# Routing in one go, an up product further on, a copy behind two silus, and three first products on ScalarE: a fused attention and mixture-of-experts kernel

## The chip, the cores and the metric

One Trainium2 chip, one of its cores. The metric is the device time of one launch in microseconds (us); lower is better. The kernel before has a median of 960.25 us over 3 runs (957.25 to 960.66).

## The reference

The input is x with 16 sequences of 512 tokens and 256 channels, all in float32. Each sequence goes through two layers with a residual sum around each:

```python
x = x + attn(layernorm(x))
x = x + ffn(layernorm(x))

# attn: token shift, three products, a running recurrence over the tokens, one product
k, v, r = mix(x, xx, time_mix_*) @ Wk, Wv, Wr
return (sigmoid(r) * wkv(w, time_first, k, v)) @ Wo

# ffn: depthwise convolution and pointwise product, routing, 8 experts, feed-forward
x1 = x + silu(conv(x) @ pw_w + pw_b)
logits = x1 @ router_w + router_b
top_v, top_i = top_k(logits, 2)
rw = sum(one_hot(top_i, 8) * softmax(top_v))        # [token, 8], two entries not zero
ye = silu(einsum('bsd,eod->bseo', x1, expert_w) + expert_b)
combined = einsum('bse,bseo->bso', rw, ye)
h = rmsnorm(x1 + combined @ out_w + out_b, norm_w)
return h + gelu(h @ ff_down_w + ff_down_b) @ ff_up_w + ff_up_b
```

All eight experts are computed for all tokens and weighted with `rw`, which is zero for six of them.

## The kernel before

Every engine runs its own program, written out by hand as a function `body(g, f, b, a, n)`, and the order inside each body is the order on that engine. The five arguments are five sequences at different stages of a pipeline: n = g + 4 is in its first layer norm and token shift, a = g + 3 in the attention products, b = g + 2 in the output product, second layer norm and convolution, f = g + 1 in pointwise product, routing and experts, and g in the last products, norm and feed-forward. `schedule` writes out the bodies at the start and at the end and loops over those in the middle. `on(seq)` says whether a stage has a sequence at all. Below, "body i" is the one in which f = i; bodies 0 to 12 have all of f, b, a and n, body 13 lacks n, body 14 lacks a as well, and body 15 lacks b.

Each instruction raises a semaphore. `Signal.at(seq, n)` is the value that it has after n rises in sequence seq, and the engines wait on such values.

TensorE's body (L450): products for k, v and r of sequence a with pieces of g's work between them, the pointwise product, the turn of `hh`, the down product, the output product (`project`, L521), then routing (L676 to L684) and the experts. The experts are 16 groups: 4 token tiles of 128 tokens with 4 groups each, i = 4t + grp. A group is 7 matmuls of 512 columns (two experts of 256), in one of two PSUM banks, `pe[:, i % 2]`, so that group i waits until silu i - 2 has read its bank (L459). Between them lie the up product (`feed_up`, L556), the turn of `xn1` (`turn_front`, L509), the turn of `xn2`, the transposes of a combined tile (`turn_combined`, L468) and the output product of the experts (`mix_out`, L489).

ScalarE's body (L727): near the end of the stages before, it casts `x1` to `x1h` (L952), loads the gelu table, makes `ffg`, `ffs` and `ffh` (L960 to L963), copies `x2` to `x2t` (L969), loads the silu table (L970) and makes silus 0 and 1. Then comes the tanh of `gap` (L976), which gives the weights of the two chosen experts, then silus with one normalised tile of `xa` between each two (L751, `normalise_front`), and so on. Silu i writes `ye[:, i % 8]`.

VectorE's body (L1074): scans and sums of the attention, `x1` and `x1l` (L1283, L1289), the statistics of the next sequence (L1167), then routing: `lg` is read from PSUM (L1318), the largest is found (`largest`, `ranked`, `first_of`, `select`), masked (L1343), and the same is done again for the second; `gap` (L1351) is the difference of the two largest. Between these small steps there are steps of the attention's recurrence (`wkv_step`), the low half of the feed-forward (L1331) and the two residual sums (`residual`, L1122). When the tanh is there, `rw` is made (L1361 to L1367), and each token tile is combined: expert 0 with L1381, experts 1 to 7 with L1385, in place in `comb`.

GpSimd's body turns the statistics into `rstd1` and `shift1` (L387 to L405), which `normalise_front` waits for.

The lines that the change touches most:

```python
act.copy(x2t[:], x2[:]).then_inc(x2t_ready.sem, 1)      # L969
act.preload_act_table_set("silu_and_others")            # L970
silus(0, (0, 1))                                        # L971
```

Of the kernel before, what the change touches and what calls it, by code (L numbers as in the profile page):

```python
# [47 lines left out]
def build(nc, x, vecs, w_attn, w_pw, w_router, w_expert, w_out, w_down, w_up, b_rows, b_down, norm_w, out):  # L48
# [11 lines left out]
    with ExitStack() as ctx:  # L60
# [176 lines left out]
        tanh_ready = sig("tanh_ready", 1)  # L237
        expert_done = sig("expert_done", NT * NG)
        ye_ready = sig("ye_ready", NT * NG)
        combined = sig("combined", NT * NE)  # L240
        t3_done = sig("t3_done", NT)
        combt_ready = sig("combt_ready", NT)
        moe_done = sig("moe_done", 2)
# [19 lines left out]
        EARLY_CONST = 5  # L263
        BIAS_CONST = 6
        DVE_CONST = BIAS_CONST + 3

        def on(seq):

# [167 lines left out]
        def _(te):  # L436
# [13 lines left out]
            def body(g, f, b, a, n):  # L450
# [16 lines left out]

                def turn_combined(seq, t):  # L468

                    te.wait_ge(combined.sem, combined.at(seq, NE * (t + 1)))  # L470


                    if t < 2:
                        if on(n):
                            te.wait_ge(xt1_ready.sem, xt1_ready.at(n, t + 1))
                        if on(g):
                            te.wait_ge(ffg_ready.sem, ffg_ready.at(g))
                        if t == 1 and on(b):
                            te.wait_ge(xt2_ready.sem, xt2_ready.at(b, 2))
                    else:  # L480
                        te.wait_ge(combt_ready.sem, combt_ready.at(seq, t - 1))
                        if on(seq + 1):
                            te.wait_ge(xt2_ready.sem, xt2_ready.at(seq + 1, t - 1))
                    for h in range(H):
                        mm = nc.tensor.transpose(pt[:, t % 2, h * P:(h + 1) * P], comb[:, t, h * P:(h + 1) * P],  # L485
                                                 ident[:])
                    mm.then_inc(t3_done.sem, 1)
# [177 lines left out]
                if on(f):  # L665
# [17 lines left out]
                            mm = nc.tensor.matmul(dst, x1l[:, h, tok], wrh[:, h, :], start=False, stop=h == H - 1)  # L683
                    mm.then_inc(routed.sem, 1)  # L684
                    experts(0)
                if on(g):
                    feed_up()
                if on(f):
                    experts(1, (0, 1, 2))
                if on(n):  # L690
                    turn_front()
                if on(f):
# [29 lines left out]
        def _(act):  # L722
# [4 lines left out]
            def body(g, f, b, a, n):  # L727
# [32 lines left out]
                def silus(t, groups):  # L760
                    for grp in groups:
                        i = t * NG + grp
                        act.wait_ge(expert_done.sem, expert_done.at(f, i + 1))

                        if combined.rises(f, EPG * (i + 1 - NY)):
                            act.wait_ge(combined.sem, combined.at(f, EPG * (i + 1 - NY)))
                        act.activation(ye[:, i % NY, :], pe[:, i % 2, :], ACT.Silu,  # L767
                                       scale=1.0 / WSCALE).then_inc(ye_ready.sem, 1)

                def copy_combined(seq, t):  # L770
                    act.wait_ge(t3_done.sem, t3_done.at(seq, t + 1))
# [181 lines left out]
                if on(g):  # L953
# [8 lines left out]
                    act.copy(ffs[:], ffg[:]).then_inc(ffh_ready.sem, 1)  # L962
                    act.copy(ffh[0:HID, :], ffg[0:HID, :]).then_inc(ffh_ready.sem, 1)  # L963
                if on(f):

                    act.wait_ge(x2_ready.sem, x2_ready.at(f))
                    if on(g):
                        act.wait_ge(xh_ready.sem, xh_ready.at(g))
                    act.copy(x2t[:], x2[:]).then_inc(x2t_ready.sem, 1)  # L969
                    act.preload_act_table_set("silu_and_others")  # L970
                    silus(0, (0, 1))  # L971

                    act.wait_ge(route.sem, route.at(f, 1))
                    if on(g):
                        act.wait_ge(route.sem, route.at(g))
                    act.activation(th[:], gap[:], ACT.Tanh, scale=0.5 / WSCALE).then_inc(tanh_ready.sem, 1)  # L976
                    for i in range(2, 6):
                        silus(i // NG, (i % NG,))
                        if on(n):
                            normalise_front((i - 2,))  # L980
                    silus(1, (2,))
                if on(n):
                    copy_front()
                if on(f):
                    silus(1, (3,))
                    if on(n):
                        fade(0, 0)
                    copy_combined(f, 0)
                    silus(2, (0,))
                    if on(n):  # L990
                        fade(0, 1)
                    for i in range(1, NG + 1):
                        silus(2 + i // NG, (i % NG,))
                        if on(b):
                            normalise_proj((i - 1,))
                    silus(3, (1,))
                if on(b):
                    copy_proj()
# [27 lines left out]
        def _(dve):  # L1026
# [47 lines left out]
            def body(g, f, b, a, n):  # L1074
# [219 lines left out]
                if on(f):  # L1294
# [21 lines left out]
                    if on(g):  # L1316
                        dve.wait_ge(route.sem, route.at(g))
                    v.tensor_copy(lg[:], pk[:, 0, 0:NT * NE].rearrange("p (t e) -> p t e", e=NE)).then_inc(logits_read.sem, 1)  # L1318
                if on(a):
                    wkv_step(2)  # L1320
                if on(f):
                    dve.wait_ge(logits_read.sem, logits_read.at(f))
                    largest(0, lg)
                if on(a):
                    wkv_step(3)
                if on(f):
                    ranked(0, lg)
                if on(g):

                    dve.wait_ge(ffh_ready.sem, ffh_ready.at(g, 1))  # L1330
                    v.tensor_tensor(ffs[HID:], ffg[HID:], ffs[HID:], ALU.subtract).then_inc(ffl_ready.sem, 1)  # L1331
                if on(f):
                    first_of(0)
                if on(b):
                    residual(0)
                if on(f):
                    select(0)
                if on(b):
                    residual(1)
                if on(f):  # L1340

                    dve.wait_ge(picks.sem, picks.at(f, 5))
                    v.scalar_tensor_tensor(out=lg2[:], in0=sel[:, 0], scalar=NEG_INF, in1=lg[:], op0=ALU.mult,  # L1343
                                           op1=ALU.add).then_inc(picks.sem, 1)
                if on(a):
                    wkv_step(4)
                if on(f):
                    dve.wait_ge(picks.sem, picks.at(f, 6))
                    largest(1, lg2)
                    dve.wait_ge(picks.sem, picks.at(f, 7))  # L1350
# [1 line left out]
                    ranked(1, lg2)  # L1352
                    first_of(1)
                    select(1)
                if on(f):

                    dve.wait_ge(tanh_ready.sem, tanh_ready.at(f))
                    if on(g):
                        dve.wait_ge(combined.sem, combined.at(g))
                    for j, s in ((0, 0.5), (1, -0.5)):  # L1360
                        v.tensor_scalar(w12[:, j, :], th[:], s, 0.5, ALU.mult, ALU.add).then_inc(route.sem, 1)  # L1361
                    dve.wait_ge(picks.sem, picks.at(f))
# [7 lines left out]
                    for t in range(NT):  # L1370
                        for grp in range(NG):
                            i = t * NG + grp
                            dve.wait_ge(ye_ready.sem, ye_ready.at(f, i + 1))
                            for k in range(EPG):
                                e = grp * EPG + k
                                src = ye[:, i % NY, k * C:(k + 1) * C]
                                if e == 0:

                                    if on(g):
                                        dve.wait_ge(t3_done.sem, t3_done.at(g, t + 1))  # L1380
                                    v.tensor_scalar(comb[:, t, :], src, rw[:, t, 0:1], None,  # L1381
                                                    ALU.mult).then_inc(combined.sem, 1)
                                else:
                                    dve.wait_ge(combined.sem, combined.at(f, t * NE + e))
                                    v.scalar_tensor_tensor(out=comb[:, t, :], in0=src, scalar=rw[:, t, e:e + 1],  # L1385
                                                           in1=comb[:, t, :], op0=ALU.mult,
                                                           op1=ALU.add).then_inc(combined.sem, 1)
# [5 lines left out]
                                convolve(b)  # L1393
                            if is_last(f) and i == 14:
                                scale_h(0, f)
                            if on(g) and i == 4:
                                last_sum()
                            if on(n) and i == 12:
                                mix(n, 0, xk)
# [42 lines left out]
```

## Time and profile before

| | |
|---|---|
| median of 3 runs | 960.25 us (957.25 to 960.66) |
| the profiled execution | 956.83 us, of which 955.0 us span |
| mean granted TensorE clock | 0.981 |
| busy: TensorE, VectorE, ScalarE, GpSimd | 875.7, 854.5, 722.0, 224.2 us |

The span runs from the first to the last instruction of one execution; the time of the execution also holds what lies around it. Busy times are shares of the span; places in the trace are us from its start. A group of instructions is named by its line, its engine, its operation, and what it writes and reads.

### The profile page before, as it was taken

Reading aid. Unit: us, or ns where it says so; the run is one execution under the profiler, and the core shown is the slowest. Engines: PE = TensorE matmul, PEld = TensorE weight load, DVE = VectorE, ACT = ScalarE, POOL = GpSimd, SP = SyncE. Lnnn points to the kernel's source line nnn. Section 1 sums busy time; section 2 is a strip of 40 time slices with the busy share of each in tenths; the row PEclk is TensorE's granted clock in tenths of the full one; section 3 lists DMA queues with packets and bytes.
Section 4 is the critical chain, followed back from the end, with each engine's and each line's share of the span. In section 5 each row is a group of like instructions: output and inputs, shape, how many; then the busy total and the mean of one; then the engine's idle time right before and its main releaser. Section 6 shows DMA issues by size and latency. Waiting matters only on the chain. (4 is left out here: it accounts for less than half of the span.)

```text
span 955.0 us, 15810 instructions
## 1 busy us (share of the span) xinstructions
PE 875.7 (92%) x4292; PEld 481.6 (50%) x4292; DVE 854.5 (89%) x1581; ACT 722.0 (76%) x1237; POOL 224.2 (23%) x472
## 2 busy tenths in 40 slices
PE   3557999999999999999999999999999999979896
PEld 1233555555545555554555555555555555445543
DVE  6897999999999999999999999999999999967563
ACT  4748697887878788787878788687978878565554
POOL 3470413131141403113140322214131221111100
PEclk9778999999999999999999999999999999999999
DMA  7110100101020100102010020101001010100000
GB/s 215 45 44 1 45 1 5 63 1 67 0 66 0 36 30 0 66 0 66 0 53 13 0 66 0 66 0 66 0 0 66 1 45 1 45 0 23 1 23 22
DMA packets 28788, 29.66 MB, mean 31 GB/s; under 512 B 2106, under 2 KB 28500, under 8 KB 28500
## 3 DMA queue, kind: packets, MB, share of 16 engines
q1 hardware_dynamic: 28756, 29.27, 9.3%
q8 instruction: 15, 0.25, 0.1%
q14 instruction: 17, 0.14, 0.0%
HBM read 20.87 MB, written 8.39 MB: 31 GB/s over the span
## 5 line engine op out<-in xcount | busy, mean ns | idle before, releaser
L1385 DVE SCALAR_TENSOR_TENSOR comb<-ye,rw,comb 128x256 f32<-128x256 f32 x448 | 216.2, 483 | 19.6 <-ACT ye L767 5.4
L767 ACT ACTIVATE ye<-pe 128x512 f32<-128x512 f32 x256 | 151.2, 596 | 106.4 <-PE pe L465 94.5
L465 PE MATMUL pe<-weh,x1l 128*128 128x512 f16 x512 | 194.0, 379 | 0.0
L464 PE MATMUL pe<-wel,x1h 128*128 128x512 f16 x512 | 194.0, 379 | 0.0
L463 PE MATMUL pe<-weh,x1h 128*128 128x512 f16 x512 | 194.0, 379 | 0.0
L461 PE MATMUL pe<-brow,ones 128*128 128x512 f16 x256 | 97.1, 379 | 18.1 <-ACT ye L767 18.1
L416 POOL TENSOR_TENSOR msv<-ms,rms_eps_c 128x2 f32<-128x2 f32 x32 | 10.9, 342 | 408.5 <-ACT sq L787 408.5
L387 POOL TENSOR_TENSOR mo<-st 128x4 f32<-128x4 f32 x32 | 21.7, 678 | 297.5 <-DVE st L1167 193.8
L465 PEld LDWEIGHTS pe<-weh,x1l 128*128 128x128 f16 x512 | 50.0, 98 | 60.5
L464 PEld LDWEIGHTS pe<-wel,x1h 128*128 128x128 f16 x512 | 50.0, 98 | 60.5
L463 PEld LDWEIGHTS pe<-weh,x1h 128*128 128x128 f16 x512 | 50.1, 98 | 50.4
L506 PE MATMUL po<-wout,combt 128*128 128x256 f32 x256 | 70.4, 398 | 0.0
L446 PE MATMUL pk<-xk,wa 128*128 128x512 f32 x128 | 64.1, 648 | 6.6 <-issue 3.5
L440 PE MATMUL pt<-ident,xn 128*128 128x128 f32 x256 | 37.0, 292 | 32.2 <-ACT xn L751 22.1
L446 PE MATMUL pk<-cv,wpw 128*128 128x512 f32 x128 | 60.9, 599 | 2.3 <-DVE cv L1139 2.3
L446 PE MATMUL pk<-xr,wa 128*128 128x512 f32 x128 | 58.0, 596 | 2.4 <-DVE xr L1147 2.4
L446 PE MATMUL pk<-xv,wa 128*128 128x512 f32 x128 | 58.9, 602 | 0.9 <-ACT kk L803 0.9
L532 PE MATMUL po<-wo,rwkv 128*128 128x256 f32 x256 | 57.9, 379 | 0.0
L532 PEld LDWEIGHTS po<-wo,rwkv 128*128 128x128 f32 x256 | 48.6, 190 | 13.4 <-issue 7.7
L440 PEld LDWEIGHTS pt<-ident,xn 128*128 128x128 f32 x256 | 30.9, 150 | 42.0 <-issue 27.0
L1185 DVE SCALAR_TENSOR_TENSOR hh<-po,rms,normw 128x256 f32<-128x256 f32 x64 | 27.9, 477 | 24.6 <-POOL rms L420 24.6
L1139 DVE SCALAR_TENSOR_TENSOR cv<-xt,vec,cv 128x512 f32<-128x512 f32 x64 | 43.8, 744 | 3.7 <-ACT cv L856 3.7
(168 smaller groups left out, 1947.4 us busy)
## 6 DMA issues: line engine op xcount, KB each, us to landing
xa<-in_x SPq DMA_DIRECT2D x16, 512.0 KB, 3.6
xres<-in_x SPq DMA_DIRECT2D x16, 512.0 KB, 4.4
out_y<-yo SPq DMA_DIRECT2D x15, 512.0 KB, 2.9
ye<-in_w_expert SPq DMA_DIRECT2D x2, 1024.0 KB, 8.2
wa<-in_w_attn SPq DMA_DIRECT2D x1, 1024.0 KB, 11.7
out_y<-yo SPq DMA_DIRECT2D x2, 256.0 KB, 2.1
wpw<-in_w_pw SPq DMA_DIRECT2D x1, 256.0 KB, 11.7
wout<-in_w_out SPq DMA_DIRECT2D x1, 256.0 KB, 6.9
```

What stands on the lines that cost most here:

```text
L440: mm = nc.tensor.transpose(pt[:, h, t * P:(t + 1) * P], src[:, t, h * P:(h + 1) * P], ident[:])
L446: mm = nc.tensor.matmul(dst, weight[:, h, m * P:(m + 1) * P], src[:, h, :], start=h == 0, stop=h == H - 1)
L461: nc.tensor.matmul(dst, ones2[:], brow[:, cols], start=True, stop=False)
L463: nc.tensor.matmul(dst, x1h[:, h, tok], weh[:, h, cols], start=False, stop=False)
L464: nc.tensor.matmul(dst, x1h[:, h, tok], wel[:, h, cols], start=False, stop=False)
L465: mm = nc.tensor.matmul(dst, x1l[:, h, tok], weh[:, h, cols], start=False, stop=h == H - 1)
L506: mm = nc.tensor.matmul(dst, combt[:, h, tok], wout[:, h, :], start=False, stop=h == H - 1)
L532: mm = nc.tensor.matmul(po[:, i, t % 2, :], rwkv[:, h, t * P:(t + 1) * P], wo2[:, h, :], start=h == 0, stop=h == H - 1)
L767: act.activation(ye[:, i % NY, :], pe[:, i % 2, :], ACT.Silu, scale=1.0 / WSCALE).then_inc(ye_ready.sem, 1)
L1139: v.scalar_tensor_tensor(out=cv[:, h, :], in0=xt2[:, h, 2 - tap:2 - tap + T], scalar=vec[:, 7 - tap, h:h + 1], in1=cv[:, h, :], op0=ALU.mu ...
L1185: v.scalar_tensor_tensor(out=hh[:, t, :], in0=po[:, i, t % 2, :], scalar=rms[:, t:t + 1], in1=normw[:], op0=ALU.mult, op1=ALU.mult).then_i ...
L1385: v.scalar_tensor_tensor(out=comb[:, t, :], in0=src, scalar=rw[:, t, e:e + 1], in1=comb[:, t, :], op0=ALU.mult, op1=ALU.add).then_inc(comb ...
```

## The change

Four things are done. On VectorE, the routing steps up to the second `select` stand together, and the steps of the recurrence, the low half and the residual sums that lay between them follow after. On TensorE, `feed_up` stands behind groups 4 and 5, not behind group 3; the last sum on VectorE stands behind group 5, not behind group 4. On ScalarE, the copy to `x2t` stands behind silus 0 and 1. And for token tiles 1, 2 and 3, ScalarE makes the product of expert 0 and its weight (`begin_combined`), with a semaphore `comb_begun`; VectorE goes on with expert 1. `combined` is raised 8 times for tile 0 and 7 times for each other, which `sums(t, n)` counts. What silu i waits for is written anew: for i under 8, all sums of the sequence before.

```diff
-        combined = sig("combined", NT * NE)
+        combined = sig("combined", NT * (NE - 1) + 1)
+        comb_begun = sig("comb_begun", NT - 1)
...
+        def sums(t, n):
+
+            return t * (NE - 1) + n + 1
...
                     experts(0)
+                    experts(1, (0, 1))
                 if on(g):
                     feed_up()
                 if on(f):
-                    experts(1, (0, 1, 2))
+                    experts(1, (2,))
...
-                        if combined.rises(f, EPG * (i + 1 - NY)):
-                            act.wait_ge(combined.sem, combined.at(f, EPG * (i + 1 - NY)))
+                        if i >= NY:
+                            old_t, old_grp = (i - NY) // NG, (i - NY) % NG
+                            act.wait_ge(combined.sem, combined.at(f, sums(old_t, EPG * old_grp + EPG - 1)))
+                        elif on(g):
+                            act.wait_ge(combined.sem, combined.at(g))
...
+                def begin_combined(t):
+
+                    act.wait_ge(route.sem, route.at(f))
+                    act.wait_ge(ye_ready.sem, ye_ready.at(f, t * NG + 1))
+                    if on(g):
+                        act.wait_ge(t3_done.sem, t3_done.at(g, t + 1))
+                    act.activation(comb[:, t, :], ye[:, t * NG % NY, 0:C], ACT.Identity,
+                                   scale=rw[:, t, 0:1]).then_inc(comb_begun.sem, 1)
...
                 if on(f):
+                    act.preload_act_table_set("silu_and_others")
+                    silus(0, (0, 1))
 
                     act.wait_ge(x2_ready.sem, x2_ready.at(f))
                     if on(g):
                         act.wait_ge(xh_ready.sem, xh_ready.at(g))
                     act.copy(x2t[:], x2[:]).then_inc(x2t_ready.sem, 1)
-                    act.preload_act_table_set("silu_and_others")
-                    silus(0, (0, 1))
...
+                    begin_combined(1)
                     silus(1, (2,))
...
                         silus(2 + i // NG, (i % NG,))
+                        if i == 1:
+                            begin_combined(2)
                         if on(b):
                             normalise_proj((i - 1,))
+                    begin_combined(3)
                     silus(3, (1,))
...
-                if on(a):
-                    wkv_step(2)
                 if on(f):
                     dve.wait_ge(logits_read.sem, logits_read.at(f))
                     largest(0, lg)
-                if on(a):
-                    wkv_step(3)
-                if on(f):
                     ranked(0, lg)
...
                     first_of(1)
                     select(1)
+                if on(a):
+                    wkv_step(2)
+                if on(g):
+
+                    dve.wait_ge(ffh_ready.sem, ffh_ready.at(g, 1))
+                    v.tensor_tensor(ffs[HID:], ffg[HID:], ffs[HID:], ALU.subtract).then_inc(ffl_ready.sem, 1)
+                if on(a):
+                    wkv_step(3)
+                if on(b):
+                    residual(0)
+                    residual(1)
+                if on(a):
+                    wkv_step(4)
...
-                                if e == 0:
+                                if e == 0 and t > 0:
+                                    dve.wait_ge(comb_begun.sem, comb_begun.at(f, t))
+                                elif e == 0:
...
-                            if on(g) and i == 4:
+                            if on(g) and i == 5:
                                 last_sum()
```

## Rows read from the trace of the kernel before

**Rows 1.** The page, part 1: busy us (share of the span), instructions, of each engine.

```profile
PE 875.7 (92%) x4292; PEld 481.6 (50%) x4292; DVE 854.5 (89%) x1581; ACT 722.0 (76%) x1237; POOL 224.2 (23%) x472
```

**Rows 2.** Line L1318: shortest, median and longest ns, first and last start.

```profile
L1318 DVE COPY lg<-pk x16: 172/173/191, 99.3 to 908.6; 128x32 f32<-128x32 f32 x16
```

**Rows 3.** TensorE's timeline: start us, us, instruction, [idle before, releaser].

```profile
482.77 0.38 PE L461 MATMUL pe<-brow,ones 128*128 128x512 f16 x1
...
484.28 0.38 PE L461 MATMUL pe<-brow,ones 128*128 128x512 f16 x1
...
487.17 0.39 PE L461 MATMUL pe<-brow,ones 128*128 128x512 f16 x1 [1.21 <-ACT ye L767]
...
498.01 0.38 PE L485 MATMUL pt<-ident,comb 128*128 128x128 f32 x2
```

**Rows 4.** Waits of the whole run: waiting, releaser, total us, times, longest us.

```profile
PE pe L461 <- ACT ye L767: 18.1, 15, 1.3
```

**Rows 5.** VectorE's timeline of the same body.

```profile
483.20 0.17 DVE L1318 COPY lg<-pk 128x32 f32<-128x32 f32 x1
483.29 1.21 DVE L1084 TENSOR_TENSOR_SCAN aa<-fd,ev 128x512 f32<-128x512 f32 x1
...
485.83 0.22 DVE L1305 TENSOR_TENSOR hit<-hit,rank 128x32 f32<-128x32 f32 x1
...
489.71 0.18 DVE L1303 TENSOR_TENSOR hit<-lg,top 128x32 f32<-128x32 f32 x1
489.93 0.19 DVE L1305 TENSOR_TENSOR hit<-hit,rank 128x32 f32<-128x32 f32 x1
...
490.48 0.24 DVE L1361 TENSOR_SCALAR w<-th 128x4 f32<-128x4 f32 x2
...
494.57 2.03 DVE L1385 SCALAR_TENSOR_TENSOR comb<-ye,rw,comb 128x256 f32<-128x256 f32 x4
...
497.65 0.34 DVE L1381 TENSOR_SCALAR comb<-ye,rw 128x256 f32<-128x256 f32 x1
498.03 0.48 DVE L1385 SCALAR_TENSOR_TENSOR comb<-ye,rw,comb 128x256 f32<-128x256 f32 x1
...
517.71 2.34 DVE L1194 TENSOR_TENSOR_SCAN pp<-decay,kk 128x512 f32<-128x512 f32 x2 [0.62 <-ACT kk L803]
...
538.26 0.17 DVE L1318 COPY lg<-pk 128x32 f32<-128x32 f32 x1
```

**Rows 6.** ScalarE's timeline of the same body.

```profile
484.16 1.04 ACT L969 COPY x2t<-x 128x1024 f32<-128x1024 f32 x1
485.22 1.28 ACT L970 ACT_TABLE_LOAD   x1
486.51 1.08 ACT L767 ACTIVATE ye<-pe 128x512 f32<-128x512 f32 x2
489.91 0.21 ACT L976 ACTIVATE th<-gap 128x4 f32<-128x4 f32 x1 [2.31 <-DVE gap L1351]
...
490.57 0.59 ACT L751 ACTIVATE xn<-xa,shift,rstd 128x256 f32<-128x256 f32 x1
...
503.04 0.60 ACT L767 ACTIVATE ye<-pe 128x512 f32<-128x512 f32 x1 [0.43 <-PE pe L465]
```

**Rows 7.** GpSimd's timeline of the same body.

```profile
484.46 1.25 POOL L388 TENSOR_TENSOR mo<-st 128x4 f32<-128x4 f32 x1
...
486.91 0.20 POOL L397 TENSOR_TENSOR mo<-mo 128x4 f32<-128x4 f32 x1
487.19 1.01 POOL L400 TENSOR_TENSOR pw<-mo,minus_half 128x4 f32<-128x4 f32 x1
...
489.74 0.21 POOL L405 TENSOR_TENSOR shift<-mo,pw 128x4 f32<-128x4 f32 x1
```

**Rows 8.** ScalarE's timeline of body 0.

```profile
105.26 0.20 ACT L976 ACTIVATE th<-gap 128x4 f32<-128x4 f32 x1 [2.46 <-DVE gap L1351]
```

**Rows 9.** The chain that ended last, in body 15: start us, us, what.

```profile
910.98 0.69 ACT L970
```

More of the change, by code:

```diff
@@ L468, in turn_combined @@
                 def turn_combined(seq, t):
-                    te.wait_ge(combined.sem, combined.at(seq, NE * (t + 1)))
+                    te.wait_ge(combined.sem, combined.at(seq, sums(t, NE - 1)))
                     if t < 2:
@@ L1323, in body @@
                     largest(0, lg)
-                if on(a):
-                    wkv_step(3)
-                if on(f):
                     ranked(0, lg)
[L1328 to L1332, printed above, removed]
                     first_of(0)
-                if on(b):
-                    residual(0)
-                if on(f):
                     select(0)
-                if on(b):
-                    residual(1)
-                if on(f):
                     dve.wait_ge(picks.sem, picks.at(f, 5))
@@ L1344, in body @@
                                            op1=ALU.add).then_inc(picks.sem, 1)
-                if on(a):
-                    wkv_step(4)
-                if on(f):
                     dve.wait_ge(picks.sem, picks.at(f, 6))
@@ L1359, in body @@
                         dve.wait_ge(combined.sem, combined.at(g))
+                        dve.wait_ge(comb_begun.sem, comb_begun.at(g))
                     for j, s in ((0, 0.5), (1, -0.5)):
@@ L1383, in body @@
                                 else:
-                                    dve.wait_ge(combined.sem, combined.at(f, t * NE + e))
+                                    if t == 0 or e > 1:
+                                        dve.wait_ge(combined.sem, combined.at(f, sums(t, e - 1)))
                                     v.scalar_tensor_tensor(out=comb[:, t, :], in0=src, scalar=rw[:, t, e:e + 1],
```

## The prediction

> **What bounds the kernel now.** I read the page first: TensorE is busy 92% of the span, VectorE 89%, ScalarE 76% [rows 1]. Two engines are nearly full, so shares decide nothing, and I went on to one pass of the loop. The read of the routing logits (L1318) comes once per body, 16 times between 99.3 and 908.6 us [rows 2], at 483.20 and at 538.26 in the middle [rows 5]: a body lasts 55.06 us there. All places below are in that body, in us of the span.
>
> TensorE's timeline of the body [rows 3]: expert group 0 begins at 482.77; groups 0 and 1 (seven matmuls of 0.216 us each, 1.51 us a group, the step from 482.77 to 484.28) end at 485.79, and group 2 starts only at 487.17. That is 1.38 us of nothing, in which group 2 waited for silu 0, because the two banks of `pe` take turns. The waits of the whole run have it as TensorE waiting for L767, 15 times for 18.1 us [rows 4]. Everything else in the body follows at the pitch of its matmuls; I found only 0.3 us more of holes. So TensorE is the bound, with one hole per body.
>
> Why silu 0 is late stands in ScalarE's timeline [rows 6]: cast `ffh`, the copy to `x2t` at 484.16 (1.04 us), a table load (1.28 us), and silu 0 and 1 at 486.51. Then ScalarE itself stands 2.31 us, until `gap` lets the tanh go at 489.91.
>
> VectorE [rows 5] has hardly a pause, but it waits 0.62 us at L1194 (517.71) for a copy of TensorE's product; so it falls back into TensorE's step once per body, and has 0.62 us to spare between 483 and 517.
>
> **The change, part by part.**
>
> *Residual copy behind two silus.* The copy leaves the stretch before silu 0. Its pitch there is 485.22 - 484.16 = 1.06 us, of which I take the 1.04 of its duration. Silu 0 then starts at 485.47, ends at 486.07, and with the 0.06 us seen between silu 0's end (487.11) and the matmul (487.17), group 2 starts at 486.13 instead of 487.17. TensorE gains 1.04 us; 0.34 us of the hole stays, table load and casts being in their old place. The copy now runs from about 486.56 to 487.60, under the matmuls of group 2 (to 487.64). Its readers are late enough: the first residual (L1122) overwrites its source and comes at about 488.7.
>
> *Routing in one go.* No instruction is added; thirteen small ones lose the long ones between them. With a long independent one behind or before, a step costs 0.09 us (483.20 to 483.29); behind its own input it costs 0.22 (489.71 to 489.93). The new chain from `lg` to the second `sel` is eleven dependent steps near 0.22, one of 0.08 (`gap` to `hit`) and 0.11 into the next: 2.67 us. Behind it come two steps of the scans and one more (3 x 1.13), the low half of the feed-forward (0.61) and two residuals (2 x 0.60): 5.20 us. Together 7.87 us, where before it took 490.48 - 483.20 = 7.28 [rows 5]. VectorE loses 0.59 us, and the combination of tile 0 moves back by it. In return `gap` is there at about 485.1, so the tanh follows the copy at 487.6 without a wait, and silu 2 meets the end of group 2 at 487.9.
>
> *Up product further on.* Eight matmuls of 0.11 us move behind two groups. Nothing is added. They need the residuals, which now end at 489.93; in their new place they start near 492.2, so that wait is covered. In the old place (489.15) they would have waited about 0.8 us. The last sum moves one group on with them; `mix_out` wants it only at 510.
>
> *First product on ScalarE.* VectorE drops three L1381. Each holds it 0.38 us until the next one (497.65 to 498.03): 1.14 us less, net of the routing 0.55 less by the end of tile 3. ScalarE gets three instructions of the form 128x256 Identity with a scale, which is that of L751: 0.49 us of pitch, 0.59 of duration [rows 6]; that is the one row of its form, so I use 0.5. Between two silus of tiles 2 and 3 there lie one L751 and 0.43 us of idle time (L767 at 503.04); the new product fills just that, and if it ran over, a silu may be late by 0.6 us before TensorE's group after next waits. The first of them waits for `rw` (L1361 at 491.07 and three short steps, about 491.8) with silu 6 and the copies of `xt1` queued behind it; ScalarE gets to it at about 493.4, so it does not wait.
>
> **Where the stall goes.** Tile 0 gains nothing from ScalarE: its combination ends at 496.60 before [rows 5], and at 497.19 after. TensorE transposes it at 498.01 before [rows 3], and would be there at 498.01 - 1.04 = 496.97 after. With 0.05 us from VectorE's end to a matmul, TensorE waits 0.27 us. Bounds: 0, if VectorE's small steps lose less, and 0.55, if the eleven steps cost 0.245 each. I take 0.27. Net gain: 0.77 us per body.
>
> The second new wait could be at `xn1`: ScalarE comes to the first L751 at about 488.4, but GpSimd's last step (L405) ended at 489.95 before [rows 7]. Silu 3 is queued behind that L751 and lets group 5 go, wanted at 490.66: L751 may start up to 490.66 - 0.06 - 0.60 - 0.49 = 489.51. GpSimd's steps take 0.20 us free (L397, beside a residual) and 1.25 beside a scan (L388). In the new order its first seven meet only small steps, the power (1.01 us) runs into a scan, and the last three end near 489.1, by my count; at 489.6 if one more step falls behind the scan. So I take no stall here, with 0 and 0.5 as bounds.
>
> **A rule against the change.** L1305 at 485.83 ran beside three GpSimd steps and took 0.22 us; its sister at 489.93 took 0.19 [rows 5, 7]. VectorE is hardly slowed. The Trainium skill, SBUF — State Buffer, "SBUF: two separate sides", says that a VectorE instruction with two SBUF inputs and a GpSimd one that reads SBUF hold a shared port for a whole instruction, the later one blocked. L388 beside the scan agrees; L1305 does not. If VectorE were blocked as GpSimd is, the routing steps of the new order would stand behind seven GpSimd steps of 0.20 us, 1.4 us in all: tile 0 would end at 498.59, TensorE wait 1.67 us, and each body be 0.63 us longer.
>
> **Sum**, against the profiled execution's own 956.83 us (span 955.0 and 1.8 around it). Bodies 1 to 12: 12 x 0.77 = 9.2. Body 0 has no copy before its silus but a late tanh [rows 8] and a 0.98 us hole from it: 0.7. Body 13 lacks the turn of `xn1` (0.87 us), so TensorE meets tile 0 earlier still: 0. Bodies 14 and 15 have no scans; the copy is on the chain that ended last in body 15 [rows 9]: 1.0 each. Total 11.9 us, or 1.24%: 944.9 for that execution. The median of the runs, 960.25, lies 0.4% above it (957.25 to 960.66); 1.24% off it gives 948.3, and I say 948.
>
> **Rivals and chances.** A change under 0.5% (4.8 us) can't be told from none. All times are on the median's scale.
> - Forecast (0.56): 0.77 us a body, own range 946 to 951.
> - Full gain (0.17): no wait at tile 0, 15 x 1.04 = 15.6: 945 (944.6). For it: VectorE's 0.59 is a difference of near sums.
> - GpSimd no faster than before (0.12): L405 at 489.95, stall 0.51 at group 5; the wait at tile 0 is then hidden. 0.53 a body: 12 x 0.53 + 2.5 = 8.9: 951.
> - Given back (0.08): tile 0 ends 0.7 us later than I count, all of the gain waits in the transpose. 0.07 a body and the tail, 3 us: 957.
> - Slower (0.05), GpSimd starved: its last four steps get one opening per long VectorE step and L405 comes only behind the last scan, at 491.3. Then group 5 waits 1.84 us, 0.80 net over 13 bodies less 2.0: 968.7. It decides from L405 about 0.7 us later than before. Against it: L397 and L400 ran in their least times beside the residuals.
> - VectorE blocked by GpSimd, with the working given above (0.02): 13 x 0.63 - 2.0 = 6.2: 966. The Trainium skill's page SBUF — State Buffer would give this one.
>
> Faster by over 0.5% takes the first three, 0.85; within 0.5% the fourth, 0.08; slower the last two, 0.07. The range, 943 to 955, reaches over the first three and the 0.2 to 0.4% by which runs differ from each other.
>
> **What the next profile should show.** The distance between two L1318 near 54.3 us. Group 2 0.34 us behind group 1. No idle time before the tanh. L1381 16 times, a new ScalarE Identity group 48 times at 0.59. A wait of some 0.3 us of L485 (or its weights) for L1385, once per body; it is the step I am least sure of. L405 in the middle bodies at 5.9 to 6.4 us after L1318 instead of 6.8. If the distance stays at 55, look at tile 0's transpose; if it grows, at L751 waiting for L405.

## The result and the profile after

The changed kernel takes 956.62 us (median of 16 runs, 952.91 to 961.33), the kernel before 961.69 (16 runs, 957.11 to 965.31). The ratio is 0.9959, 95% interval 0.9942 to 0.9976: 0.41% faster, where 1.2% was forecast and the forecast itself called a change under 0.5% one that can't be told from none. The time lies outside the range of 943 to 955. The profiled execution took 956.12 us, its span 954.3, at a mean granted clock of 0.980.

The page, part 1, against [rows 1]: VectorE has 48 instructions fewer and 7 us less, ScalarE 48 and 19 us more.

```profile
PE 879.2 (92%) x4292; PEld 480.8 (50%) x4292; DVE 847.5 (89%) x1533; ACT 741.1 (78%) x1285; POOL 214.0 (22%) x472
```

The read of the logits, once per body (it is L1340 now; the columns are the shortest, median and longest ns, then the first and last start):

```profile
L1340 DVE COPY lg<-pk x16: 172/174/192, 103.8 to 907.9; 128x32 f32<-128x32 f32 x16
```

This row and [rows 2] say most of it. From the first read to the last it was 908.6 - 99.3 = 809.3 us and is 804.1: 5.2 us gained; the difference of the medians is 5.07. That the two agree so well is in part chance, since each read-to-read time comes from one execution. The first read comes 4.5 us later, so that the two spans differ by 0.7 us only. What stands before the first read is no part of the change, and experiment e7 is about it.

One body of the loop, on VectorE:

```profile
485.19 0.17 DVE L1340 COPY lg<-pk 128x32 f32<-128x32 f32 x1
...
487.74 0.19 DVE L1335 TENSOR_TENSOR sel<-rank,first 128x32 f32<-128x32 f32 x1
487.85 1.22 DVE L1106 TENSOR_TENSOR_SCAN aa<-fd,ev 128x512 f32<-128x512 f32 x1
489.10 0.69 DVE L1363 TENSOR_TENSOR ffs<-ffg,ffs 64x512 f16<-64x512 f32 x1
489.82 1.23 DVE L1110 TENSOR_TENSOR_SCAN bb<-fd,gd 128x512 f32<-128x512 f32 x1
...
497.34 2.03 DVE L1405 SCALAR_TENSOR_TENSOR comb<-ye,rw,comb 128x256 f32<-128x256 f32 x4
...
519.34 2.34 DVE L1216 TENSOR_TENSOR_SCAN pp<-decay,kk 128x512 f32<-128x512 f32 x2 [0.51 <-ACT kk L821]
...
539.89 0.17 DVE L1340 COPY lg<-pk 128x32 f32<-128x32 f32 x1
```

The same body on TensorE, whose ready times are read from the pitch of its matmuls:

```profile
486.27 0.38 PE L466 MATMUL pe<-brow,ones 128*128 128x512 f16 x1
...
488.19 0.39 PE L466 MATMUL pe<-brow,ones 128*128 128x512 f16 x1 [0.25 <-ACT ye L776]
...
498.82 0.38 PE L470 MATMUL pe<-weh,x1l 128*128 128x512 f16 x1
499.61 0.41 PE L490 MATMUL pt<-ident,comb 128*128 128x128 f32 x2 [0.41 <-DVE comb L1405]
```

And on ScalarE:

```profile
485.62 0.61 ACT L981 CAST ffh<-ffg 64x512 f16<-64x512 f32 x1
486.25 1.28 ACT L983 ACT_TABLE_LOAD   x1
487.54 1.08 ACT L776 ACTIVATE ye<-pe 128x512 f32<-128x512 f32 x2
488.51 1.05 ACT L989 COPY x2t<-x 128x1024 f32<-128x1024 f32 x1
489.45 0.22 ACT L994 ACTIVATE th<-gap 128x4 f32<-128x4 f32 x1
```

How to read them: the body lasts 539.89 - 485.19 = 54.70 us, not 55.06. Group 1 starts at 486.27 and is over 1.51 us later, at 487.78; group 2 starts at 488.19. The hole was 1.38 us and is 0.41. The tanh no longer waits. But tile 0's transpose, which started right behind its group before [rows 3], now starts at 499.61, although the matmul ahead of it started at 498.82 and the pitch is 0.22: a new hole of 0.57 us. VectorE ended tile 0 at 497.34 + 2.03 = 499.37, 14.18 us after the read; before it was 13.40 [rows 5]. The waits of the whole run (total, times, longest us) have the old hole nearly gone, against [rows 4], and the new one in its place:

```profile
PE pt L490 <- DVE comb L1405: 5.7, 13, 0.8
...
PE pe L466 <- ACT ye L776: 4.0, 14, 0.4
```

### The profile page after: what moved, and what is told of

Read it like the earlier page. It is cut to its first block and busy times, and to the rows that moved or that the text cites. A ratio compares the mean times of both kernels' runs of the same rounds, so it can differ in the third digit from the quotient of the medians.

```text
span 954.3 us, 15851 instructions
## 1 busy us (share of the span) xinstructions
PE 879.2 (92%) x4292; PEld 480.8 (50%) x4292; DVE 847.5 (89%) x1533; ACT 741.1 (78%) x1285; POOL 214.0 (22%) x472
## 3 DMA queue, kind: packets, MB, share of 16 engines
HBM read 20.87 MB, written 8.39 MB: 31 GB/s over the span
## 5 line engine op out<-in xcount | busy, mean ns | idle before, releaser
L392 POOL TENSOR_TENSOR mo<-st 128x4 f32<-128x4 f32 x32 | 10.0, 312 | 340.5 <-DVE st L1189 197.2
L405 POOL TENSOR_TENSOR pw<-mo,minus_half 128x4 f32<-128x4 f32 x32 | 47.0, 1470 | 2.5
```

The costliest lines, as they stand in the source:

```text
L405: nc.gpsimd.tensor_tensor(pw[:, 0], mo[:, 3], minus_half[:], ALU.pow).then_inc(ready.sem, 1)
```

## The experiments

All times within a body are us after its read of the logits. From body 4 on, the looped bodies of one kernel agree within 0.03 us (in e9 within 0.06). Most experiments are one run each, and are called so. The body's length in the trace is what tells the cases apart. The total, and the time from read to read too, also hold the start and the bodies at the end, where the granted clock falls to its lower level for 3.4 us at a time, at other places in other executions: body 13 takes 52.32 us in the changed kernel, with such a fall in it, and 51.18 us in e7, without one. So a difference of one or two us between two totals says nothing here.

**e1, the copy back before silu 0.**

```diff
-                    act.preload_act_table_set("silu_and_others")
-                    silus(0, (0, 1))
-
                     act.wait_ge(x2_ready.sem, x2_ready.at(f))
...
                     act.copy(x2t[:], x2[:]).then_inc(x2t_ready.sem, 1)
+                    act.preload_act_table_set("silu_and_others")
+                    silus(0, (0, 1))
```

> The changed kernel with the copy to x2t in its old place, before the silu table load. Theory (two holes hide one another): the hole before group 2 grows from 0.42 to 1.37 us, but TensorE then comes 0.95 us later to the transpose of tile 0 and no longer waits the 0.57 us there, so a looped body takes 54.70 + 0.95 - 0.57 = 55.08 us. Rival (the copy's place is worth its whole 0.95 us, the wait at tile 0 has another cause and stays): 55.65 us. Rival (the copy's place is worth nothing): 54.70 us.

Measured: 957.49 us, one run (before: 962.04). A body is 540.45 - 485.40 = 55.05 us: the kernel before's, to 0.01. TensorE waits before group 2 as it did, and hardly at the transpose:

```profile
PE pe L466 <- ACT ye L776: 17.3, 14, 1.3
...
PE pt L490 <- DVE comb L1404: 0.8, 2, 0.5
```

So the two holes are one stall in two places. 0.95 us leave group 2, 0.57 come back at the transpose, and moving the copy is worth 0.35 us of a body.

**e2, the three first products back on VectorE** (`begin_combined` and its waits removed, `combined` counted 8 for each tile).

```diff
-                    begin_combined(1)
                     silus(1, (2,))
...
-                        if i == 1:
-                            begin_combined(2)
...
-                    begin_combined(3)
                     silus(3, (1,))
```

> The changed kernel with the three first products back on VectorE. Theory: VectorE now has 0.51 us to spare at its yearly meeting with TensorE, the wait before the running maximum; three products cost it 1.14 us, so it comes 0.63 us late there and a looped body takes 55.33 us, with the 0.57 us hole at tile 0 unchanged. Rival (the products lie off the path, moving them is worth nothing): 54.70 us.

Measured: 968.56 us, one run. The body is 548.28 - 492.85 = 55.43 us, 0.73 longer. The products cost VectorE 3 x 0.38 = 1.14 us [rows 5]. In the changed kernel it had 0.51 us of idle time before the scan `pp` (the row of L1216 above); here the sum before the scan ends at 527.67 and the scan starts at 527.77, so 0.10 us of idle time stay and 0.41 are used up. 1.14 - 0.41 = 0.73; the 0.63 expected had counted on all of the 0.51. On TensorE, tile 0's transpose (first row) waits as it did, 14.43 us after the read against 14.42, and a wait for VectorE that was not there comes ahead of the product with `xk`:

```profile
507.28 0.41 PE L489 MATMUL pt<-ident,comb 128*128 128x128 f32 x2 [0.42 <-DVE comb L1387]
523.80 3.69 PE L450 MATMUL pk<-xk,wa 128*128 128x512 f32 x8 [0.30 <-DVE xk L1155]
```

Moving the products is needed, although VectorE is idle at one place of the body in either kernel. It leaves tile 0's transpose as it is.

**e3, the transpose one group later** (and ScalarE's copy of it behind silu 8).

```diff
                     experts(1, (3,))
+                    experts(2, (0,))
                     turn_combined(f, 0)
-                    experts(2)
+                    experts(2, (1, 2, 3))
...
-                    copy_combined(f, 0)
                     silus(2, (0,))
+                    copy_combined(f, 0)
```

> The changed kernel with TensorE's transpose of tile 0 one expert group later (behind group 8), and ScalarE's copy of it behind silu 8. Theory (the missing gain waits in that transpose): the hole of 0.57 us goes, and VectorE becomes the bound with 0.06 us, so a looped body takes 54.13 to 54.20 us. Rival (another loop, through ScalarE or VectorE, holds the body at its length and the hole only moves): 54.6 to 54.7 us.

Measured: 947.06 us, one run. The first and last read, and the transpose in the body that begins at 480.50:

```profile
L1341 DVE COPY lg<-pk x16: 172/174/192, 101.9 to 900.1; 128x32 f32<-128x32 f32 x16
```

```profile
495.86 0.38 PE L490 MATMUL pt<-ident,comb 128*128 128x128 f32 x2
```

534.77 - 480.50 = 54.27 us a body and no idle time before the transpose. 0.43 us of the 0.57 are got. VectorE's idle time before `pp` is then 514.27 - 514.14 = 0.13 us, about what e2 leaves it, so VectorE sets the rest (e8 tests this). From read to read it is 798.2 us, 5.9 less than in the changed kernel.

**e4, tile 0 earlier instead**: the scan step that stood last before `rw` goes behind tile 0.

```diff
-                if on(a):
-                    wkv_step(4)
...
+                            if on(a) and i == 3:
+                                wkv_step(4)
```

> The changed kernel with the last scan step (1.13 us) moved on VectorE from before the weights of the experts to behind tile 0. Tile 0 ends 1.13 us earlier, all else on VectorE stays. Theory (tile 0's end on VectorE is what TensorE waits for): the hole of 0.57 us goes, a looped body takes 54.13 to 54.20 us, as with the later transpose. Rival (the hole comes from what TensorE does before the transpose, not from VectorE): 54.70 us.

Measured: 952.45 us, one run, body 539.37 - 484.93 = 54.44, from read to read 800.3 us. Tile 0 ends 13.07 after the read, the transpose starts right behind its group at 13.85, and the hole is gone. e3 and e4 take away the same hole from its two sides.

**e5, the order of the waits at the transpose**: `combined` waited for last.

```diff
-                    te.wait_ge(combined.sem, combined.at(seq, sums(t, NE - 1)))
...
                             te.wait_ge(xt2_ready.sem, xt2_ready.at(seq + 1, t - 1))
+                    te.wait_ge(combined.sem, combined.at(seq, sums(t, NE - 1)))
```

> The changed kernel with TensorE's wait for the combined tile behind the other waits of the same transposes, not ahead of them. In the looped bodies 0.24 us lie between VectorE's end of tile 0 and the transpose, in bodies 1 and 12, which are written out, 0.06. Theory (in the loop each further wait behind the one that blocks has a value to work out first): the 0.24 become 0.06, the hole 0.57 becomes 0.39, a looped body takes 54.52 us. Rival (the 0.18 us are something else of the loop, as a slower signal from VectorE): 54.70 us.

Measured: 954.15 us, one run. VectorE, then TensorE:

```profile
495.12 2.03 DVE L1403 SCALAR_TENSOR_TENSOR comb<-ye,rw,comb 128x256 f32<-128x256 f32 x4
```

```profile
497.21 0.44 PE L488 MATMUL pt<-ident,comb 128*128 128x128 f32 x2 [0.24 <-DVE comb L1403]
```

VectorE ends at 497.15 and the transpose starts 0.06 us later, against 499.61 - 499.37 = 0.24 in the changed kernel. The body is 537.52 - 482.96 = 54.56 us. So some 0.15 us of the new hole were not VectorE's lateness but the waits that TensorE still had to go through behind `combined`.

**e6, the routing interleaved again as before**, all else as changed: the five pieces of recurrence, low half and residuals back between the small steps.

```diff
+                if on(a):
+                    wkv_step(2)
                 if on(f):
...
                     largest(0, lg)
+                if on(a):
+                    wkv_step(3)
...
                     first_of(0)
+                if on(b):
+                    residual(0)
                 if on(f):
                     select(0)
+                if on(b):
+                    residual(1)
```

> The changed kernel with VectorE's routing steps between the long ones again, as before. Theory: gap comes 6.6 us after the logits are read, not 2.0, so the tanh and silu 2 behind it are late, and with the up product no longer ahead of group 4 TensorE waits there until silu 2 is done at 7.5 us, 1.5 us; tile 0 ends in time. A looped body takes 54.70 + 1.49 - 0.57 = 55.62 us, longer than before the change. Rival (the routing's place is only a cost to VectorE, 0.78 us at tile 0): 54.13 us.

Measured: 1004.94 us, one run, body 565.54 - 507.40 = 58.14: longer, as expected, but by 2.5 us a body more than expected. The chain is in three timelines of one body, VectorE, ScalarE and TensorE:

```profile
511.97 0.69 DVE L1144 TENSOR_TENSOR x<-po,xres 128x512 f32<-128x512 f32 x1 [0.78 <-ACT x2t L989]
```

```profile
510.72 1.05 ACT L989 COPY x2t<-x 128x1024 f32<-128x1024 f32 x1
514.98 0.20 ACT L994 ACTIVATE th<-gap 128x4 f32<-128x4 f32 x1 [3.21 <-DVE gap L1373]
```

```profile
515.78 0.39 PE L466 MATMUL pe<-brow,ones 128*128 128x512 f16 x1 [2.18 <-ACT ye L776]
```

The residual that stands between the routing steps needs the copy, which is now late; so `gap` and the tanh are late, the silus queue behind the tanh, and a group of experts waits for them. The hole before group 4 is 2.35 us by the pitch of the matmuls, where 1.49 was expected. That is 0.86 of the 2.5 us. The rest is the granted clock, which falls behind the hole (last section). There two matmuls stand 0.43 us apart and not 0.22:

```profile
517.66 0.63 PE L470 MATMUL pe<-weh,x1l 128*128 128x512 f16 x1
518.09 0.63 PE L466 MATMUL pe<-brow,ones 128*128 128x512 f16 x1
```

From group 4 to the transpose it is 17.89 - 8.39 = 9.50 us, and at the full clock, by e4, 13.85 - 6.04 = 7.81: the fall costs 1.69 us. Together 54.70 - 0.57 + 2.35 + 1.69 = 58.17, against 58.14 read. So some 1.75 us of the 3.44 that this body is longer are the order itself.

**e10 and e11, one part alone, put into the kernel before.** e10 has only the copy's move (the diff of e1 the other way round), e11 only the routing in one go.

> The kernel before with only the copy to x2t moved behind silus 0 and 1. Theory (the copy alone does harm): the first residual sum on VectorE waits for the copy, which now ends about 4.4 us after the logits are read and not 2.0, so gap, tanh and silu 2 move back and group 4 starts near 8.2 us instead of 7.9; a looped body takes 55.2 to 55.5 us against 55.06. Rival (the copy's place alone gives what the change gives): 54.1 to 54.7 us.

Measured: 971.95 us, one run (before: 959.79), body 549.42 - 493.82 = 55.60. A little over the 55.2 to 55.5 expected, since the tanh comes at 7.61 and group 4 at 8.43. The wait of e6 is there:

```profile
DVE x L1123 <- ACT x2t L972: 15.6, 15, 3.0
```

> The kernel before with only the routing steps of VectorE put together. Theory: gap is there early, but silu 0 is as late as before, so the hole before group 2 stays 1.37 us; VectorE loses 0.78 us to the dependent steps against 0.60 us that it had to spare, so a looped body takes 55.1 to 55.3 us against 55.06. Rival (an early gap is worth something by itself): under 55.0 us.

Measured: 964.44 us, one run, body 541.83 - 486.55 = 55.28. The old hole stays, and the 0.6 us that VectorE had to spare are used up.

Each of these two parts alone makes the body longer, by 0.54 and by 0.22 us. The copy can go behind the silus only because the routing no longer has a residual in it, and the routing pays only through that and with the products off VectorE. The up product's new place was not taken back alone in any run; what it is worth by itself is not shown.

**e8, the last two routing steps interleaved again, on top of e3**: they have no part in `gap`, so nothing waits for them early.

```diff
                     ranked(1, lg2)
-                    first_of(1)
-                    select(1)
                 if on(a):
                     wkv_step(2)
+                if on(f):
+                    first_of(1)
...
                     wkv_step(3)
+                if on(f):
+                    select(1)
```

> As e3 (transpose of tile 0 one group later), and of the routing steps only those that gap needs, and the two behind it, stand together; the last two lie between the long steps again. Theory (with the hole at tile 0 gone VectorE is the bound by 0.1 to 0.15 us, and the two steps cost it 0.13 us each less): 54.13 to 54.17 us for a looped body against 54.28. Rival (VectorE is not the bound there): 54.28 us.

Measured: 948.46 us, one run, body 536.38 - 482.28 = 54.10, 0.17 less than e3; from read to read 899.6 - 104.9 = 794.7 us. The time is not below e3's 947.06: the first read comes 3.0 us later, and from the last read to the end it is 1.9 us more.

**e7, a guard at the start**, on the changed kernel. The kernel's first GpSimd steps met VectorE's first conversions. Changed kernel, GpSimd and VectorE:

```profile
8.12 1.88 POOL L405 TENSOR_TENSOR pw<-mo,minus_half 128x4 f32<-128x4 f32 x1
10.08 2.27 POOL L407 TENSOR_TENSOR rstd<-pw,sqrt_c 128x4 f32<-128x4 f32 x1
12.30 1.18 POOL L408 TENSOR_TENSOR pw<-pw,half_sqrt_c 128x4 f32<-128x4 f32 x1
13.56 2.25 POOL L410 TENSOR_TENSOR shift<-mo,pw 128x4 f32<-128x4 f32 x1
```

```profile
8.73 1.23 DVE L1091 TENSOR_SCALAR weh<-ye 128x2048 f16<-128x2048 f32 x1 [2.08 <-DMA ye<-in_w_expert]
9.99 2.29 DVE L1093 SCALAR_TENSOR_TENSOR wel<-ye,weh 128x2048 f16<-128x2048 f32 x1
```

```diff
             def expert_parts():
-
+                dve.wait_ge(rstd1_ready.sem, rstd1_ready.per)
```

> The changed kernel with one more wait and nothing else: VectorE's first conversion of the expert weights waits until GpSimd has made the first rstd and shift. Theory (the run-to-run spread of the start is GpSimd blocked by long conversions): first shift ends near 10 us, first read of the logits at 99.2 us, and the median is about 952 us, 4 to 5 us under the changed kernel's 956.6; looped bodies stay at 54.70 us. Rival (the gain seen with all edits together came from the other edits): 956 to 957 us.

Measured: 955.31 us, median of 7 runs (950.31 to 956.71), ratio to the kernel before (10 runs, median 959.79) 0.9956, interval 0.9938 to 0.9975. Its GpSimd:

```profile
8.16 1.02 POOL L405 TENSOR_TENSOR pw<-mo,minus_half 128x4 f32<-128x4 f32 x1
9.26 0.20 POOL L407 TENSOR_TENSOR rstd<-pw,sqrt_c 128x4 f32<-128x4 f32 x1
...
9.69 0.20 POOL L410 TENSOR_TENSOR shift<-mo,pw 128x4 f32<-128x4 f32 x1
```

The start is cured in the profile: the first read comes at 99.3 us, not 103.8, and the two executions have the same falls of the clock before it. The median is another matter: about 952 was expected, the ratio is nearly the changed kernel's own (0.9959), and the runs still differ by 6 us. The profiled execution, 950.31 us, is the fastest of the seven and has the highest mean granted clock, 0.983; the other six have 0.975 to 0.979, and the ten runs of the kernel before have 0.982 in the middle. One fall of 3.4 us takes 0.0018 off the mean of such a span. So the two medians were not taken at the same clock. The difference of 0.006 is 5.7 us of a span of 955 us, an estimate of the most that it can have cost, and that could hide the gain. Why the clocks differ is not shown, and neither is that the guard makes the kernel faster.

**e9, all of it**: e8 with the waits of e5 and the guard of e7 (the diffs above together).

> As e8, with the combined wait last, and with VectorE's first conversion of the expert weights held until GpSimd has the first rstd and shift. Over six profiles the first read of the logits came between 99.3 and 106.6 us, as GpSimd's first shift ended between 10.2 and 16.0 us. Theory (GpSimd's short steps are blocked by VectorE's long conversions if these start first): shift ends at about 10 us in all runs, the first read of the logits comes at 99 us or before, runs spread less, and the kernel takes about 943 us. Rival (the start varies for other reasons, such as the transfers): the first read stays between 99 and 107 us and the time near 948 us.

Measured: 943.55 us, median of 6 runs (942.67 to 946.73), against 962.14 (11 runs, 957.74 to 966.26): ratio 0.9821, interval 0.9794 to 0.9849. It is the fastest version of this study, by its median; its six runs lie within 4.1 us. A looped body takes 54.11 to 54.17 us, no less than in e8: with the transpose one group later, the order of the waits gives nothing more. What its profile has over that of e8 is the start, with the first read at 99.1 us and not 104.9.

## Why the prediction was wrong

**Where the bound is: right.** TensorE with one hole per body was the bound. The body went with its holes, and e1 gives the old body back. VectorE is close behind: with tile 0's hole gone (e3) it is the next bound.

**The step that failed: the wait at tile 0's transpose.** It was taken as 0.27 us with bounds of 0 to 0.55. In the looped bodies it is 0.57. It came out of three terms. VectorE's end of tile 0 moved back by 14.18 - 13.40 = 0.78 us, not 0.59. The small steps were right: from 485.19 to 487.85 is 2.66 us, and 2.67 was forecast. The long ones behind them were not: the half-width L1363 has a pitch of 489.82 - 489.10 = 0.72, and the scan ahead of it 489.10 - 487.85 = 1.25, where 0.61 and 1.13 were put. Then the waits behind `combined` cost TensorE 0.24 us from VectorE's end, not 0.05, a figure for which the prediction had no row; e5 shows it. Against that stands the smaller gain at group 2, which lets TensorE come later: 0.27 + 0.19 + 0.19 less the 0.09 of the next paragraph = 0.56, and 0.57 is read. The bounds had been drawn round the small steps alone. (The 2.67 of the prediction takes 0.225 for each of its eleven steps; with the 0.22 that it names the sum is 2.61. The measured 2.66 bears out the total.)

**The copy.** Forecast 1.04, measured 0.95 at silu 0: silu 0 started 3.31 us after the read [rows 5, 6] and starts 487.54 - 485.19 = 2.35 after it (0.96, with rounding). Before, the copy began 0.52 us after the start of the cast and the table load 1.06 after that; now the table load begins 486.25 - 485.62 = 0.63 us after the cast: 1.58 - 0.63 = 0.95. I had taken away the copy's pitch and kept the overlap of cast and copy, which a table load doesn't have here. 0.95 less 0.57 and rounding is the 0.36 us that a body gained, where 0.77 was forecast: over bodies 1 to 12, of which body 1 gained 0.55, 4.5 us instead of 9.2.

**Body 0.** Forecast 0.7, measured 0.2. Its 0.98 us hole is gone, but its transpose waits too, since the routing costs VectorE the same there:

```profile
117.19 0.44 PE L490 MATMUL pt<-ident,comb 128*128 128x128 f32 x2 [0.56 <-DVE comb L1405]
```

**Bodies 13 to 15.** Body 13 went from 52.85 to 52.32 us, each with one fall of the clock in it. In e1, with the copy in its old place, and in e7, with the copy in its new one, no fall lies in it, and it takes 51.19 and 51.18. So its 0.5 us is less than what the clock does there, and the forecast of 0 for it is not refuted. Body 14 was to gain 1.0 and gained nothing: before, its groups stand at 1.51 us from each other with no hole.

```profile
865.78 0.38 PE L461 MATMUL pe<-brow,ones 128*128 128x512 f16 x1
867.28 0.38 PE L461 MATMUL pe<-brow,ones 128*128 128x512 f16 x1
868.80 0.38 PE L461 MATMUL pe<-brow,ones 128*128 128x512 f16 x1
```

I gave body 14 the hole of the others without looking. ScalarE is not late there: its silus wait for TensorE's groups, silu 1 for 0.91 us. In body 15 the silus came earlier as forecast ([rows 9] shows the table load; the copy, 1.04 us from 909.93, ends right ahead of it), but the end did not. The last read to the end of the span is 46.4 us in both. The granted clock of the last stretch differs; first the kernel before, then the changed one (the columns behind the busy times: granted clock, DMA share, GB/s):

```profile
946.00:949.00 3.00, 1.77 (x11) 1.31 (x12) 2.65 (x5) 0.59 (x1) 0.08 (x1) 1.00 0.00 0
```

```profile
946.00:949.00 3.00, 2.22 (x9) 1.07 (x7) 1.18 (x2) 1.11 (x3) 0.00 (x0) 0.69 0.24 86
949.00:952.00 3.00, 1.01 (x4) 0.43 (x4) 1.11 (x2) 0.66 (x2) 0.00 (x0) 0.50 0.01 1
```

The last down product was caught in it, having started 38.81 us after the last read and not 39.77; the chains that ended last:

```profile
948.38 1.15 PE pe L585 x4
```

```profile
946.70 1.71 PE pe L590 x4
```

0.56 us of the 0.95 went there. The rest went in steps too small for me to name. Other executions end otherwise: in e3, e4, e5, e6 and e10, all with the copy behind the silus, the clock stays full after the last read until the last 2 us, much as in the kernel before, and from the last read to the end it is 45.2 to 45.3 us, 1.1 to 1.2 less than before. So the 1.0 us for body 15 was right where the clock holds. But in those five a fall of the clock lies in body 14, which takes 43.9 to 45.5 us and not 42.65, so the whole gains nothing by it. What decides where the clock falls is not shown.

**The sum.** 0.2 + 4.5 + 0.5 + 0 + 0 = 5.2 us instead of 11.9, which is what the two reads show and the medians too.

**The rivals.** GpSimd was no late one: its last step ends at 4.66 us after the read, earlier than the 5.9 I named, and it had been 6.75 [rows 5, 7]. VectorE was not blocked by it either: while GpSimd makes its first seven steps, VectorE's routing steps take what they take elsewhere.

```profile
485.84 0.23 DVE L1327 TENSOR_TENSOR hit<-hit,rank 128x32 f32<-128x32 f32 x1
...
487.29 0.19 DVE L1327 TENSOR_TENSOR hit<-hit,rank 128x32 f32<-128x32 f32 x1
```

L1327 at 485.84 had GpSimd's steps beside it, that at 487.29 only the power: 0.04 us lie between them. The rule of the Trainium skill, SBUF — State Buffer, "SBUF: two separate sides", by which the later of the two is blocked, holds in one direction in this trace, GpSimd behind VectorE (2.27 us for a step of 0.20, in e7's rows), and not in the other. The same rows show more: GpSimd's power (L405) starts at 8.12, the conversion L1091 at 8.73; the conversion takes 1.23 us, as it does in e7 with no GpSimd step beside it, and the power, which was first, takes 1.88 instead of 1.02. "Given back" came nearest: tile 0 was to end 0.7 us later than counted, it ended 0.2 later, and the waits added as much again. That the time is the 957 of this rival is luck: it gave 0.07 us a body and 3 us in all, the runs show 0.36 and 5.1, and the median of the kernel before is 961.69 over 16 runs where the prediction started from 960.25. I had given it 0.08 because I held only VectorE's small steps for uncertain.

## What to carry to other kernels

When a stall is taken away from the bounding engine, list every later place where it meets another engine, with the slack of each; the gain is the smallest of them, and a late partner's new cost comes off the same slack. Such a meeting point moves cheaply: one group of matmuls ahead of the transpose (e3) was worth 0.43 us of a body, the change itself 0.36. And count the holes of the first and last bodies one by one; a pattern of the loop need not hold there.

## What was not expected of the hardware

- **Small GpSimd steps behind long VectorE ones at the start.** Four steps of 0.20 to 1.02 us took 1.18 to 2.27 beside the conversions, and the whole start came 4.5 us later. How many steps are caught hangs on both starts. In the kernel before, the power started at 7.60 us and the conversion at 8.94, and only the last step was caught. In e4 and e8 the conversion started no later, at 8.90, but the power at 8.13 and 8.16, and GpSimd was done at 15.98. In e1, e3, e5, e6 and e10 the conversion started at 9.06 to 9.31 and GpSimd was done at 12.7 to 12.9. The late power is no part of the change, since e10 has it too. In the profiles of e1 to e6, e8, e10 and e11, none with the guard, the first read lies between 101.2 and 106.6 us; in those of e7 and e9, with it, at 99.3 and 99.1. Not all of this is GpSimd: in e11 no step was caught, and its 101.2 comes with a fall of the clock at 88.9 us.
- **Waits behind the wait that blocks.** From VectorE's end to TensorE's start it is 0.24 us in the looped body shown, and 171.50 - (169.34 + 2.10) = 0.06 in body 1, which is written out; with the order of the waits changed it is 0.06 in the loop. What in the loop makes those waits dear is not shown.
- **A VectorE instruction with no overlap.** L1363, 64 partitions from the upper half, has a pitch of 0.72 us for 0.69 of duration, and the scan ahead of it too keeps its full length (1.25 for 1.22). Full-width neighbours overlap by 0.1. L1363 also writes float16 and waits for ScalarE's cast; which of these takes the overlap away is not shown.
- **The clock after a hole.** In e6, TensorE stands 2.18 us, and the granted clock falls behind that from full (2.4 GHz) to its lower level (1.2 GHz), once in each looped body; windows of 2 us around and behind its end (granted clock third from the end):

```profile
515.00:517.00 2.00, 1.22 (x5) 0.56 (x6) 1.59 (x9) 2.00 (x5) 0.00 (x0) 0.87 0.00 0
517.00:519.00 2.00, 2.00 (x7) 0.66 (x5) 1.93 (x5) 0.85 (x3) 0.00 (x0) 0.50 0.00 0
```

In the body of e10 that begins at 493.82, TensorE stands 1.33 us before the same group, and the granted clock stays at 1.00.
